# Two attentions over one context: even batches' turned keys kept in DRAM, odd batches' context loaded by rows

### What is the reference?

```python
# x: (32, 56, 128) f32, ctx: (32, 1500, 128) f32, bias: (1, 16, 56, 1500) f32
x = x + tanh(g_xattn[0]) * L0_xattn(layernorm(x), ctx, ctx, bias, w_out)   # 16 heads of 8
x = x + tanh(g_ffn[0])   * L0_ffn(layernorm(x), ...)                       # mixture of 8 experts
x = x + tanh(g_xattn[1]) * L1_xattn(layernorm(x), ctx, ctx, scale)         # one head of 128, no bias
x = x + tanh(g_ffn[1])   * L1_ffn(layernorm(x), ...)                       # mixture of 8 experts

def L1_xattn(query, key, value, scale):
    qk = einsum('bqd,bkd->bqk', query, key)
    return einsum('bqk,bkd->bqd', softmax(qk * scale, axis=-1), value)
```

### Which lines change?

After the first attention has stacked the keys of an even batch, their transposed halves (`keys_T[0]`, 128 x 2 x 1512 float16, 6048 bytes in a partition) are also stored to a DRAM tensor `k_kept`. The second attention reads them back (`load_turned`) into `k2_loaded`, and its scores read the even batch's keys from there, in blocks of 126 columns of which 125 are used. Its `turn_keys`, `keys_high` and `keys_low` now handle the odd batch alone. The odd batch's context is loaded with twelve neighbouring keys in a partition (6144 contiguous bytes), where it had 125 neighbouring keys down the partitions; scores and values of that batch then run in the same changed order of keys. The even batch's context is still loaded as before, for the values.

```diff
+        k_kept = nc.dram_tensor("k_kept", (B // 2, P, 2, KC * KE), F16)
...
+        KR = KC * KE + S2
+        k2_loaded = [ptT[:, KR * r:KR * r + KC * KE].bitcast(F16).rearrange("p (h n) -> p h n", h=2) for r in range(2)]
+        k2_turned = [ptT[:, KR * r + KC * KE:KR * (r + 1)].bitcast(F16).rearrange("p (h n) -> p h n", h=2) for r in range(2)]
...
+        ctx_rows = ctx_.rearrange("b (p c) d -> b p (c d)", c=KC)
...
             # mixture0_tensor
-            turn_keys(pe, 0, 0, 0, lambda j: None, range(2, TH))
-            turn_keys(pe, 0, 0, 1, lambda j: after_keys(pe, j, 1))
+            turn_keys(pe, 0, 0, lambda j: None, range(2, TH))
...
         def second_attention_sync(sp):
+            def load_turned(p):
+                sp.dma_start(k2_loaded[p % 2], k_kept[p, :, :, :]).then_inc(k2_in[p % 2], 16)
+
             def load(p, w):
-                for u in range(2):
-                    for rows in PARTS:
-                        sp.dma_start(kv2[w][u][rows, :].rearrange("p (c d) -> p c d", d=D),
-                                     ctx_v[2 * p + u, rows, :, :]).then_inc(ctx2_in[w][u], 16)
+                for rows in PARTS:
+                    sp.dma_start(kv2[w][0][rows, :].rearrange("p (c d) -> p c d", d=D),
+                                 ctx_v[2 * p, rows, :, :]).then_inc(ctx2_in[w][0], 16)
+                for rows in PARTS:
+                    sp.dma_start(kv2[w][1][rows, :], ctx_rows[2 * p + 1, rows, :]).then_inc(ctx2_in[w][1], 16)
...
-            for p in range(1, NP2 - RING + 1):
-                sp.wait_ge(pv2, p)
-                load(p + RING - 1, (p - 1) % RING)
+            sp.wait_ge(y_part, PAIRS)
+            load_turned(0)
+            sp.wait_ge(y_part, 3 * PAIRS)
+            load_turned(1)
+            for p in range(NP2 - 2):
+                if 0 < p <= NP2 - RING:
+                    sp.wait_ge(pv2, p)
+                    load(p + RING - 1, (p - 1) % RING)
+                sp.wait_ge(scored2, p + 1)
+                load_turned(p + 2)
...
             # second_attention_tensor, scores
+                    if j == 0:
+                        pe.wait_ge(k2_in[r], 16 * (p // 2 + 1))
+                    pe.wait_ge(k2_low, TH * p + j + 1)
                     for i, (qh, kh) in enumerate(PRODUCTS):
+                        loaded = k2_loaded[r][:, kh, KTE * j:KTE * (j + 1)].rearrange("p (c k) -> p c k", k=KE)[:, :, 0:KP]
+                        for u, keys_of in enumerate((loaded, k2_turned[r][:, kh, KT * j:KT * (j + 1)])):
+                            last = pe.matmul(ps_s[HALF * u:HALF * (u + 1), j, 0:KT], q2[:, r, qh, u, :], keys_of,
+                                             start=i == 0, stop=i == 2)
...
             scores(0, 0)
-            for u in range(2):
-                turn_keys(pe, 1, 0, u, lambda j: after_keys(pe, j, 2 + u))
+            turn_keys(pe, 1, 0, lambda j: after_keys(pe, j, 1))
...
             # second_attention_tensor, pair
-                if left > 1:
-                    turn_keys(pe, w2, k2, 0, lambda j: after_probs(pe, j, p))
-
                 for c in range(KC):
                     if c == 2 * CT and left > 1:
-                        turn_keys(pe, w2, k2, 1, lambda j: after_keys(pe, j, keys_before(p) + 1))
+                        turn_keys(pe, w2, k2, lambda j: after_probs(pe, j, p))
+                    if c == 0:
+                        pe.wait_ge(ctx2_in[w][0], LOADED * (k + 1))
...
             # first attention, stack_keys
+                if u == 0:
+                    sp.dma_start(k_kept[b // 2, :, :, :], keys_T[u][:, :, :]).then_inc(kept, 16)
...
             # first attention, keys_out
+                    if b % 2 == 0:
+                        act.wait_ge(kept, 16 * (b // 2))
```

More of the change, by code:

```diff
@@ L137, in flamingo @@
         WH = E * F1 // 2
-        LATE = 4 * S2 + KC * P
+        LATE = 2 * (KC * KE + S2) + KC * P
         w1_parts = [ptT[:, LATE:LATE + WH], bias_flat[:, 2 * E * F1:2 * E * F1 + WH]]
@@ L154, in flamingo @@
         x_out = ptT[0:RT, 0:TR * D].rearrange("p (i d) -> p i d", d=D)
-        k2T = ptT[:, 0:4 * S2].bitcast(F16).rearrange("p (r u h n) -> p r u h n", r=2, u=2, h=2)
-        p2T = ptT[:, 4 * S2:4 * S2 + KC * P].rearrange("p (c n) -> p c n", n=P)
+        KR = KC * KE + S2
+        k2_loaded = [ptT[:, KR * r:KR * r + KC * KE].bitcast(F16).rearrange("p (h n) -> p h n", h=2) for r in range(2)]
+        k2_turned = [ptT[:, KR * r + KC * KE:KR * (r + 1)].bitcast(F16).rearrange("p (h n) -> p h n", h=2) for r in range(2)]
+        p2T = ptT[:, 2 * KR:2 * KR + KC * P].rearrange("p (c n) -> p c n", n=P)
         kst_f = kst[:, :, :].rearrange("p a n -> p (a n)").bitcast(F32)
@@ L273, in flamingo @@
         q2_high = sem("q2_high")
+        kept = sem("kept")
+        k2_in = [sem(f"k2_in{r}") for r in range(2)]
         k2_high = sem("k2_high")
@@ L574, in mixture0_tensor @@
                     spread_scale(pe, 2, (k - 11) // 4)
-            turn_keys(pe, 0, 0, 0, lambda j: None, range(0, 2))
+            turn_keys(pe, 0, 0, lambda j: None, range(0, 2))
             centre(pe, 2, 3)
@@ L592, in mixture0_scalar @@
                 root(act, 2, c)
-            keys_high(act, 0, 0, 0, range(0, 2))
+            keys_high(act, 0, 0, range(0, 2))
             square(act, 2, 3)
             root(act, 2, 3)
-            keys_high(act, 0, 0, 0, range(2, TH))
-            keys_high(act, 0, 1, TH)
+            keys_high(act, 0, 0, range(2, TH))
         def mixture0_vector(dve):
@@ L627, in mixture0_vector @@
             invert_std(dve, 2, 2)
-            keys_low(dve, 0, 0, 0, range(0, 2))
+            keys_low(dve, 0, 0, range(0, 2))
             copy_centred(dve, 2, 3)
@@ L631, in mixture0_vector @@
             invert_std(dve, 2, 3)
-            keys_low(dve, 0, 0, 0, range(2, TH))
-            keys_low(dve, 0, 1, TH)
+            keys_low(dve, 0, 0, range(2, TH))
             scale(dve, 2, 3)
@@ L644, in after_probs, with turn_keys @@
                 pe.wait_ge(p2_dve, p + 1)
-        def turn_keys(pe, w, k, u, free, banks=range(TH)):
-            pe.wait_ge(ctx2_in[w][u], LOADED * (k + 1))
+        def turn_keys(pe, w, k, free, banks=range(TH)):
+            pe.wait_ge(ctx2_in[w][1], LOADED * (k + 1))
             for j in banks:
@@ L652, in turn_keys, with keys_high, keys_low @@
                     cc = CT * j + c
-                    last = pe.transpose(ps_t[:, j, KP * c:KP * (c + 1)], kv2[w][u][0:KP, D * cc:D * (cc + 1)], id_sb[0:KP, 0:KP])
+                    last = pe.transpose(ps_t[:, j, KP * c:KP * (c + 1)], kv2[w][1][0:KP, D * cc:D * (cc + 1)], id_sb[0:KP, 0:KP])
                 last.then_inc(t2_raw, 1)
-        def keys_high(act, r, u, count, banks=range(TH)):
+        def keys_high(act, r, count, banks=range(TH)):
             for j in banks:
                 act.wait_ge(t2_raw, count + j + 1)
-                act.activation(k2T[:, r, u, 0, KT * j:KT * (j + 1)], ps_t[:, j, 0:KT], ACT.Copy).then_inc(k2_high, 1)
-        def keys_low(dve, r, u, count, banks=range(TH)):
+                act.activation(k2_turned[r][:, 0, KT * j:KT * (j + 1)], ps_t[:, j, 0:KT], ACT.Copy).then_inc(k2_high, 1)
+        def keys_low(dve, r, count, banks=range(TH)):
             for j in banks:
                 dve.wait_ge(k2_high, count + j + 1)
-                dve.tensor_tensor(k2T[:, r, u, 1, KT * j:KT * (j + 1)], ps_t[:, j, 0:KT], k2T[:, r, u, 0, KT * j:KT * (j + 1)],
+                dve.tensor_tensor(k2_turned[r][:, 1, KT * j:KT * (j + 1)], ps_t[:, j, 0:KT], k2_turned[r][:, 0, KT * j:KT * (j + 1)],
                                   ALU.subtract).then_inc(k2_low, 1)
@@ L670, in turned_before @@
         def turned_before(p, use):
-            return TH * (3 * p + 4 + use - (2 if p == NP2 - 1 else 0))
+            return TH * (2 * p + 2 + use - (1 if p == NP2 - 1 else 0))
         def keys_before(p):
-            return 2 * min(p + 2, NP2)
+            return min(p + 2, NP2)
         def second_attention_sync(sp):
+            def load_turned(p):
+                sp.dma_start(k2_loaded[p % 2], k_kept[p, :, :, :]).then_inc(k2_in[p % 2], 16)
             def load(p, w):
-                for u in range(2):
-                    for rows in PARTS:
-                        sp.dma_start(kv2[w][u][rows, :].rearrange("p (c d) -> p c d", d=D),
-                                     ctx_v[2 * p + u, rows, :, :]).then_inc(ctx2_in[w][u], 16)
+                for rows in PARTS:
[3 more added lines that the diff above has]
+                    sp.dma_start(kv2[w][1][rows, :], ctx_rows[2 * p + 1, rows, :]).then_inc(ctx2_in[w][1], 16)
             sp.wait_ge(attended, B)
+            sp.wait_ge(kept, 16 * NP2)
             for dst, src in late:
@@ L753, in second_attention_scalar @@
             exponent(0, 0)
-            for u in range(2):
-                keys_high(act, 1, u, TH * (2 + u))
+            keys_high(act, 1, TH)
             def pair(p, w, k, left, first=False):
@@ L761, in pair @@
```

(21 more changed lines are left out.)

### What did one profiled run look like?

The page is one execution under the profiler, slowest core; times in us unless marked ns, Lnnn a source line. Parts: engine busy times, 40 slices in busy tenths (PEclk is TensorE's granted clock), DMA queues, the critical chain, the costliest instruction groups (busy, mean ns, idle before and its releaser), DMA issues.

```text
span 1227.4 us, 34103 instructions
## 1 busy us (share of the span) xinstructions
PE 1162.0 (95%) x13540; PEld 924.6 (75%) x13540; DVE 805.8 (66%) x2198; ACT 801.8 (65%) x1443; POOL 635.0 (52%) x630
## 2 busy tenths in 40 slices
PE   5379999999999999999999999989899999999998
PEld 4269999999999999999999988734688888344443
DVE  2157777777777777777777775352676772687776
ACT  3157777777777777777777765231566562899997
POOL 1178878888888888888888874082011100000000
PEclk8579999999999999999999999676999997899999
DMA  6663444344444434444444420940088740000000
GB/s 157 176 187 97 103 113 115 95 115 102 115 107 108 121 93 112 101 116 113 98 120 97 112 54 3 262 93 0 7 174 174 153 101 1 1 1 9 8 1 16
DMA packets 150407, 114.49 MB, mean 93 GB/s; under 512 B 30548, under 2 KB 131336, under 8 KB 150248
## 3 DMA queue, kind: packets, MB, share of 16 engines
q1 hardware_dynamic: 149864, 111.30, 37.7%
q10 hardware_dynamic: 384, 1.00, 0.3%
HBM read 62.75 MB, written 3.07 MB: 54 GB/s over the span
## 4 chain that ended last, share of the span: by engine, by line
PE 91%; DVE 2%; DMA 2%; ACT 1%; POOL 1%; SPq 1%; issue 1%; DVEq 0%
PE ps_t L1437 24%; PE ps_o L1452 13%; PE ps_s L1427 12%; PE ps_s L879 5%; PE ps_o L851 4%; PE ps_t L653 4%; PE ps_m L1402 3%; PE ps_o L889 3%; PE ps_m L889 3%; PE ps_s L814 3%; PE ps_t L837 2%; PE ps_m L1468 2%; PE ps_t L879 1%; PE ps_s L372 1%; PE ps_o L1461 1%; PE ps_t L900 1%
## 5 line engine op out<-in xcount | busy, mean ns | idle before, releaser
L1315 DVE CUSTOM_DVE_ANT_0 sc<-ps_s,bias_sb 128x500 f32<-128x500 f32 x672 | 442.0, 675 | 197.6 <-PE ps_s L1427 193.5
L1239 ACT ACTIVATE ptT<-ps_t 125x512 f32<-125x512 f32 x672 | 382.4, 614 | 188.2 <-PE ps_t L1437 180.0
L1437 PEld LDWEIGHTS ps_t<-id_sb,sc 128*125 128x125 f32 x2688 | 401.3, 188 | 22.9 <-issue 0.2
L1437 PE MATMUL ps_t<-id_sb,sc 128*125 128x128 f32 x2688 | 405.1, 273 | 0.0
L1153 POOL TENSOR_SCALAR sc<-sc,negmax 128x1500 f32<-128x1500 f32 x224 | 340.2, 1519 | 110.8 <-DVE negmax L1323 110.6
L1427 PE MATMUL ps_s<-kst,qbd 120*128 120x500 f16 (+2 forms) x672 | 257.4, 384 | 23.3 <-POOL qbd L1138 23.2
L1452 PE MATMUL ps_o<-ptT,vp 125*32 125x112 f32 x6144 | 173.7, 261 | 0.0
L1452 PEld LDWEIGHTS ps_o<-ptT,vp 125*32 125x32 f32 x6144 | 143.0, 110 | 15.4 <-issue 0.2
L1138 POOL TENSOR_TENSOR qbd<-qs,window_sb 120x280 f16<-120x280 f16 (+2 forms) x160 | 85.5, 560 | 41.0 <-DMA qs<-q_rows 41.0
L989 DVE TENSOR_TENSOR kst<-kst 128x448 f16<-128x448 f32 x128 | 77.9, 622 | 41.2 <-ACT kst L967 40.8
L1427 PEld LDWEIGHTS ps_s<-kst,qbd 120*128 120x128 f16 (+2 forms) x672 | 67.4, 100 | 43.2 <-POOL qbd L1138 23.7
(11 more groups left out here) (214 smaller groups left out, 1600.3 us busy)
## 6 DMA issues: line engine op xcount, KB each, us to landing
kv<-in_ctx_dram SPq DMA_DIRECT2D x24, 672.0 KB
kst<-kT SPq DMA_DIRECT2D x96, 118.1 KB
kst<-hl SPq DMA_DIRECT2D x96, 118.1 KB
kvx<-in_ctx_dram SPq DMA_DIRECT2D x12, 672.0 KB
kst<-in_ctx_dram SPq DMA_DIRECT2D x12, 672.0 KB
kst<-kT SPq DMA_DIRECT2D x96, 70.9 KB
kst<-hl SPq DMA_DIRECT2D x96, 70.9 KB
normed<-in_ctx_dram SPq DMA_DIRECT2D x8, 672.0 KB
```

Of the source, the lines that this page charges most:

```text
L1239: act.activation(turned(t, q), ps_t[0:KP, q, :].rearrange("p (c r) -> p c r", r=P), ACT.Exp).then_inc(probs, 1)
L1315: dve.tensor_tensor_reduce(out=sc[:, s, KT * j:KT * (j + 1)], in0=ps_s[:, j, 0:KT], in1=bias_sb[:, t, KT * j:KT * (j + 1)], scale=SCALE0, ...
L1437: last = pe.transpose(ps_t[0:KP, q, P * c:P * (c + 1)], sc[:, slot(n), KP * cc:KP * (cc + 1)], id_sb[:, :])
```

### How fast was the old version?

| | |
|---|---|
| time, median of three runs | 1225.06 us |
| the profiled execution's own time | 1229.2 us |
| its span | 1227.4 us |
| PE busy | 1162.0 us (95%) |
| PE weight load busy | 924.6 us (75%) |
| DVE busy | 805.8 us (66%) |
| ACT busy | 801.8 us (65%) |
| POOL busy | 635.0 us (52%) |
| share of PE in the chain that ended last | 91% |

### Did it help?

The edit cost 1.4% of the run time.

The kernel after takes 1242.05 us (median of four runs, 1238.35 to 1246.54) against 1224.89 us before (four runs, 1222.12 to 1225.94). The ratio is 1.0145, 95% interval 1.0108 to 1.0183: slower by 17 us, and outside the predicted range. The profiled execution's span is 1239.7 us, 12.3 us longer than the one shown of before.

What follows compares the result with a forecast made beforehand. TensorE bound the second attention; afterwards it would wait for DMA about every second pair. Wins of 6 us (twelve pairs), 3 us (two pairs) and 6 us (start), less about 1.5 us for stores, made 14 us: 1211 us, between 1197 and 1225.

Steps and rivals of the forecast that it cites:

- the time of a pair's three loads: Second attention: three loads of 0.77 MB, 3.0 us plus two of about 2.35 us, 7.7 us in all.
- the time of the pair behind a wait: Second attention: TensorE's pair falls from about 9.2 us to about 7.6 us, used for every pair.
- The saving: Second attention: one batch's key turning removed, about 22 us in 14 pairs plus 6 us ahead of the first pair.
- The rate of the long rows: Second attention's loads: 6000 bytes a partition at 322 GB/s, about 2.35 us each, against 3.0 us for 512-byte rows.
- The kept keys' place and the wait in every second pair: Second attention: kept keys last in the queue, so TensorE waits about every second pair; a pair takes 8.7 us.
- The estimate of 2 us until the first bytes: Second attention: an estimated 2 us from a pair's end to its load's first bytes.
- The clock: TensorE, second attention: 7.6 us a pair in the sum; a clock drop in new waits only in the slower case.
- the prediction's own formula: Second attention, time of a pair: (7.6 + 7.7 + 2) / 2 = 8.7 us.
- The strongest way to end slower: Second attention: large loads at most 255 GB/s, TensorE's clock drops, pair 10 us or more, about 1232 us; slower: chance 0.13.
- The first attention's extra stores: First attention: they fit in DMA's idle half there, but the first stands in the start's queue, about 1.5 us.
- The 1.5 us foretold for the start: Start of the second attention: the first extra store stands in its queue and costs about 1.5 us.

### Why was the prediction wrong?

It foretold 1211 us, 14 us less; the kernel became 17 us slower. Its mechanism, that TensorE must wait for the kept keys in every second pair, was right, and two terms of its sum were mis-sized: the time of a pair's three loads, and the time of the pair behind a wait. It priced a cycle of two pairs at 17.3 us: one pair of TensorE (7.6 us), 2 us until its loads start and 7.7 us for the loads. The cycle in the trace took 22.7 us. The pair behind the wait has 2.9 us of the difference (10.5 us for 7.6), the landing of the loads 2.5 us (12.2 us for 9.7). Some six such cycles make up most of the 31 us between 1211 and 1242 us.

The main cause is the reading back of the kept keys (the even batches' transposed keys), a third load of 0.77 MB for each pair in a stage whose DMA then needs more time than TensorE. With that reading back left out, all else as changed, the kernel took 1203.2 us. The reading back thus costs 38.8 us, against 22 us that the change saves. It costs in two ways. The kept keys stand behind the context load in the queue: with their load moved ahead of it the kernel took 1227.8 us, 14.3 us less. The other 24.5 us are the bytes: with only the high halves read back, which is half of these bytes, still ahead of the context load, it took 1207.2 us.

- The saving, "about 28 us" at most (22 us for the even batches' keys that TensorE no longer turns, 6 us at the start): right in kind, 6 us too high. Without the reading back it measured 21.9 us (1203.2 against 1225.1 us of before on the same chip), and a pair took 7.9 us, where 7.6 us was foretold.
- The rate of the long rows. This is the first step that failed. From 322 GB/s, read where the bias is loaded early in the kernel, the prediction priced each load of 6000 bytes a partition at 2.35 us and the three loads of a pair at 7.7 us, about even with TensorE. Once the kept keys were asked for first, DMA was never idle in the stage and moved 226 GB/s, 10.2 us a pair. Loading all context in long rows brought that to 232 GB/s only; with the odd batch's context in 512-byte runs again the kernel took 1246.8 us, 4.7 us more. So the length of the rows, from which the rate was read, decided little here. The 322 GB/s was not the rate of long rows either: it is the mean of a stretch in which the bias's loads, at 410 GB/s, were followed by a load in 512-byte runs.
- The kept keys' place and the wait in every second pair: right. Pairs of 7.9 and of about 14 us alternate in the trace, and TensorE stood still for 27.85 us. But from the issue of a pair's loads to the landing of the kept keys it takes 12.0 us, where 7.7 + 2 us was foretold. The estimate of 2 us until the first bytes was no cause of that: DMA moved nothing for 1 us, and the other 11.0 us are the loads, with about 0.5 MB of the next pair's context among them.
- The clock. This is the second step that failed: the sum held TensorE's pair at 7.6 us after a wait too. Behind a wait of 4.4 us the granted clock was between its two levels, 1.2 and 2.4 GHz, over the pair (0.76), and the pair took 10.5 us; over the whole stage the same matmuls took 11.15 us longer than in the kernel without the reading back, in which nothing waits. With both terms as measured the prediction's own formula, (10.5 + 12.2) / 2, gives 11.4 us a pair, and 11.1 us were seen over ten pairs. The strongest way to end slower that it named, rates no better than those of 512-byte runs together with a falling clock, is what happened; it was put at 1232 us.
- The first attention's extra stores: right that they fit. From its 113th to its 766th us the kernel after does what the one before did from its 115th to its 768th, 653 us in both, with DMA's share up from 0.41 to 0.47. The 1.5 us foretold for the start were not lost in the profiled execution: the second attention's first turning of probabilities came 5.1 us earlier than before (874.8 for 879.9 us), where 6 less 1.5 us were foretold.

### What carries over to other kernels?

Work that is made once and read back later is paid for in the stage that reads it: set that stage's bytes, at the rate that a trace shows for these same loads in this stage and not for others with rows of the same length, against the compute time that will be left after the saving, and not against the time before it. A load that is wanted soon belongs ahead of the loads that are wanted later, at the first moment its buffer is free; behind them it waits for their bytes, here even for some of the loads issued after it. A wait that recurs in every cycle is priced with the slower clock behind it as well as with its length.

### What was not expected of the hardware?

The rate of DMA in a stage was not that of its row length, nor that of a full queue. With the kept keys asked for first, the second attention's loads moved 226 GB/s with 512-byte runs among them and 232 GB/s with none, the DMA engines fully busy in both. Yet early in the kernel before, four bias loads one behind the other (128 partitions of 6000 bytes each) moved 410 GB/s. And context in rows of 6144 bytes, with no other load beside it while the ring was first filled, moved 251 GB/s (the kernel with all context in long rows). The engines were full in both stretches:

```profile
59.80:66.00 6.20, 3.46 (x22) 2.15 (x23) 2.04 (x7) 2.02 (x2) 5.08 (x5) 0.50 1.00 410
```

```profile
788.00:800.00 12.00, 10.81 (x34) 5.45 (x33) 5.14 (x19) 8.68 (x13) 2.20 (x3) 0.82 1.02 251
```

The kept keys' last part, while no other load was under way, moved at 328 GB/s; busy times from 899.4 to 900.8 us of the kernel after:

```profile
899.40:900.80 1.40, 1.40 (x30) 1.31 (x24) 0.63 (x2) 1.40 (x2) 0.00 (x0) 1.00 0.84 328
```

What holds the context's loads, and the kept keys beside them, at 225 to 255 GB/s was not tried and stays open. One difference that no run tested is that the context is loaded in parts of 112 and 13 partitions, the bias and the kept keys in 128 at once. On the Trainium skill's page "DMA: Bandwidth & Descriptors", section "Bandwidth", one load of 1 MB issued from GpSimd moves 341 GB/s; the kept keys' last part, issued from SyncE, comes near that, the bias's loads lie above it, and the second attention's stay a third below it.

In the kernel after, the granted clock fell with each of the six waits of 3.6 to 5.5 us (behind the one of 4.57 us it was 0.61 over the scores that followed). It also fell where a wait came in every pair but was 2.5 us at the longest, only less often: with the kept keys asked for first, the 0.95 of the stretch from 911 to 985 us is full clock with two drops to the lower level, of some 3 us each; busy times of one of them:

```profile
929.40:932.70 3.30, 3.30 (x25) 2.72 (x24) 2.10 (x5) 1.57 (x3) 0.00 (x0) 0.50 1.18 219
```

The two levels are those that the Trainium skill's page "TensorE: Matmul & The Clock Gate" gives in its section "What's actually happening"; the scores at 3.96 us and at 2.08 us agree with a factor of two between them.
